# Ranking the ties of step 1 with a sign from ScalarE and one mask per tile

### What does this kernel compute?

```python
def _adj_from_feats(Xa, W1, W2, W3):
    logits = (Xa @ W1) @ W2 @ (Xa @ W3).T / TAU
    idx = jnp.argsort(-logits, axis=1)
    vals = jnp.take_along_axis(logits, idx, axis=1)
    csum = jnp.cumsum(jax.nn.softmax(vals, axis=1), axis=1)
    k_i = jnp.sum(csum < P_NUC, axis=1) + 1
    keep = ...            # the k_i first in sorted order
    return jax.nn.softmax(jnp.where(keep, logits, -jnp.inf), axis=1)

for s in range(STEPS):    # STEPS = 2
    A = _adj_from_feats(Xa, W1, W2, W3)
    Xf, Xb, Xa = Rf @ Xf, Rb @ Xb, A @ Xa
    Z = Z + (Xf @ U1[s] + Xb @ U2[s] + Xa @ U3[s])
```

### What does the change do?

In step 1, ScalarE writes the sign of threshold minus value (1, 0 or -1) in 16 bits into a buffer that lies over weights, one tile at a time. VectorE finds the ties, as 1/2048 each, counts them along the row in 16 bits, adds the sign to the count, and one mask keeps what is below the quota: values above the threshold are negative, ties hold their rank, values below are at 1 or more. The mass for the flags comes from the count of ties at the row's end. In step 1 the check of a pair's flags moves into the probe round, as it stands in step 0, and the pair is released behind that round. GpSimd adds a pair's product to z behind the next tiles' adjacency products of the same turn.

```diff
--- before.py
+++ after.py
@@ -126,6 +126,9 @@
         nbias = sb("nbias", [P, 2 * G4])
         zsum = sb("zsum", [P, 2 * G4])
         target = sb("target", [P, 2 * G4])
+        unit = sb("unit", [P, 2 * G4])
+        quota = sb("quota", [P, 2 * G4])
+        side = u3[:, :, :].rearrange("p a n -> p (a n)").bitcast(F16)
         low0 = sb("low0", [P, G4])
         cur = sb("cur", [P, 2 * G4, 2])
         lo = sb("lo", [P, 2 * G4, 2])
@@ -183,6 +186,9 @@
         s_zld = sem("z_loaded")
         s_out = [sem("out_stored0"), sem("out_stored1")]
         s_dve = sem("dve_chain")
+        s_set = sem("quad_settled")
+        s_u = sem("sides_ready")
+        s_side = sem("sides_used")
         s_fb = sem("branch_chain")
         s_ms = sem("constants_set")
         s_dms = sem("search_constants_set")
@@ -400,12 +406,12 @@
                 z_s(j)
             for k in range(NP - 1):
                 any_flag(NP + k)
-                for u in (2 * k - 2, 2 * k - 1):
-                    if u >= 0:
-                        z_a(u)
                 for j in (2 * k + LEAD, 2 * k + LEAD + 1):
                     if j < NT:
                         z_s(j)
+                if k < NP - 2:
+                    z_a(2 * k)
+                    z_a(2 * k + 1)
                 if k % 2 == 1 and k < NP - 3:
                     steps(NQ + 2 + k // 2)
             pool.wait_ge(s_em, 2 * NT - 3)
@@ -540,6 +546,14 @@
                 act.wait_ge(s_em, NT + t + 1)
                 act.wait_ge(s_za, NT + t)
                 act.activation(ta[:, :], pA[:, 0:D], ACT.Copy, scale=dinv[:, col(NT + t):col(NT + t) + 1]).then_inc(s_Ae, 1)
+
+            def sides(t):
+
+                act.wait_ge(s_set, t // G4 + 1)
+                if t > 0:
+                    act.wait_ge(s_side, t)
+                act.activation(side[:, :], ew_of(NT + t), ACT.Sign, bias=tf[:, col(NT + t):col(NT + t) + 1],
+                               scale=-1.0).then_inc(s_u, 1)
 
             def g_copy(t, psum):
                 if t == 0:
@@ -637,6 +651,12 @@
 
             for j in range(0, NT + LEAD, 2):
                 u = j - LEAD
+                if u >= 0:
+                    if u < NT - 2:
+                        sides(u)
+                        sides(u + 1)
+                    if u == NT - G4:
+                        sides(u + 2)
                 if j < NT:
                     if 0 < j < G4:
                         exps(NT + G4 + j)
@@ -652,6 +672,8 @@
                     kept_columns(NT + u + 1, 0, 4)
                     if u + 2 * G4 < NT:
                         exps(NT + u + 2 * G4 + 1)
+                    if u == NT - G4:
+                        sides(u + 3)
                     a_scaled(u + 1)
 
 
@@ -870,6 +892,35 @@
                 link(dve.scalar_tensor_tensor(em_of(T), tie, ties[:, c:c + 1], em_of(T), ALU.is_lt, ALU.mult,
                                               accum_out=kept[:, c:c + 1]))
 
+            def keep_ranked(T):
+
+                c, b = col(T), T % G4
+                tie = junk[:, :, :].rearrange("p a n -> p (a n)").bitcast(F16)
+                rank = low[:, 0:N // 2].bitcast(F16)
+                link(dve.tensor_scalar(tie, ew_of(T), tf[:, c:c + 1], 1.0 / N, ALU.is_equal, ALU.mult))
+                link(dve.tensor_tensor_scan(rank, tie, tie, 0.0, ALU.add, ALU.max))
+                dve.wait_ge(s_u, T - NT + 1)
+                dve.scalar_tensor_tensor(mass[:, c:c + 1], rank[:, N - 1:N], unit[:, c:c + 1], above[:, b:b + 1], ALU.mult, ALU.add)
+                link(dve.tensor_tensor(tie, rank, side[:, :], ALU.add))
+                dve.nop().then_inc(s_side, 1)
+                if T % NT >= 2 and T % NT < NT - 2 or T in (NT, NT + 1):
+                    dve.wait_ge(s_emu, NCH * (T - 1))
+                link(dve.scalar_tensor_tensor(em_of(T), tie, quota[:, c:c + 1], ew_of(T), ALU.is_lt, ALU.mult, accum_out=kept[:, c:c + 1]))
+
+            def flag_ranked(k):
+
+                T = 2 * k
+                C, B = parts(T, 2)
+                f = flags[:, k % 2, :]
+                link(dve.tensor_scalar(qa[:, B], tf[:, C], TOP, -BIG, ALU.is_gt, ALU.mult))
+                link(dve.tensor_tensor(mass[:, C], mass[:, C], qa[:, B], ALU.add))
+                link(dve.tensor_tensor(f[:, 0:2], mass[:, C], target[:, C], ALU.is_lt))
+                link(dve.tensor_tensor(f[:, 0:2], f[:, 0:2], short[:, C], ALU.mult))
+                dve.tensor_copy(f[:, 2:4], f[:, 0:2])
+                dve.tensor_copy(f[:, 4:6], f[:, 0:2])
+                link(dve.tensor_tensor(f[:, 6:7], f[:, 0:1], f[:, 1:2], ALU.add))
+                dve.nop().then_inc(s_fl, 1)
+
             def halve(T, chain):
 
                 link, mark, done, fresh = chain
@@ -953,6 +1004,10 @@
                     settle(cur, T, G4, main)
                 else:
                     settle(hi, T, G4, main)
+                    C = parts(T, G4)[0]
+                    dve.tensor_scalar(unit[:, C], tf[:, C], float(N), None, ALU.mult)
+                    link(dve.tensor_scalar(quota[:, C], ties[:, C], 1.0 / N, None, ALU.mult))
+                    dve.nop().then_inc(s_set, 1)
 
             def keep_pair(s, k):
 
@@ -1040,16 +1095,14 @@
                     more = q < NQ - 1
                     begin(T)
                     for h in range(2):
-                        keep_pair(s, k + h)
                         if s == 0:
-                            probe_round(s, T, half * h, lambda latest: check_pair(s, k + h, latest))
+                            keep_pair(s, k + h)
                         else:
-                            drop_ties(T - G4 + 2 * h, main)
-                            drop_ties(T - G4 + 2 * h + 1, main)
-                            check_pair(s, k + h)
+                            keep_ranked(T - G4 + 2 * h)
+                            keep_ranked(T - G4 + 2 * h + 1)
+                            flag_ranked(k + h)
+                        probe_round(s, T, half * h, lambda latest: check_pair(s, k + h, latest))
                         release_pair(s, k + h)
-                        if s == 1:
-                            probe_round(s, T, half * h)
                         if more:
                             row_max(T + G4 + 2 * h)
                         elif s == 0 and h == 1:
@@ -1064,9 +1117,9 @@
                     dve.nop()
                     fresh()
                 k = (S0 + NT) // 2 - 2
-                keep_pair(s, k)
-                keep_pair(s, k + 1)
                 if s == 0:
+                    keep_pair(s, k)
+                    keep_pair(s, k + 1)
                     inverse_sums()
                     qk_low(1, 2, qk_banks[0])
                     for h in range(2):
@@ -1075,15 +1128,16 @@
                     qk_low(1, 3, qk_banks[1])
                 else:
                     T = 2 * k
-                    drop_ties(T, main)
-                    drop_ties(T + 1, main)
+                    keep_ranked(T)
+                    keep_ranked(T + 1)
+                    flag_ranked(k)
+                    keep_ranked(T + 2)
                     check_pair(s, k)
                     release_pair(s, k)
-                    drop_ties(T + 2, main)
+                    keep_ranked(T + 3)
+                    flag_ranked(k + 1)
                     check_pair(s, k + 1)
-                    release_one(T + 2)
-                    drop_ties(T + 3, main)
-                    release_one(T + 3)
+                    release_pair(s, k + 1)
 
 
             def centre():
```

### What did one profiled run look like?

How to read it: one execution, slowest core, us unless ns; L and a number is a source line. 1 busy time by engine, 2 the same in 40 slices (tenths; PEclk the granted TensorE clock), 3 DMA queues, 4 the chain that set the end, 5 groups by cost and what they waited for, 6 DMA issues and landing times.

```text
span 1732.8 us, 13633 instructions
## 1 busy us (share of the span) xinstructions
PE 1174.0 (68%) x4548; PEld 813.5 (47%) x4548; DVE 1347.6 (78%) x2121; ACT 365.8 (21%) x1028; POOL 232.5 (13%) x140
## 2 busy tenths in 40 slices
PE   4788885974548899885875487504310739989888
PEld 2456664663437454333352345203200627777776
DVE  2798878774690694989899999989898757777776
ACT  3454442433112431002020202001000121111111
POOL 0000001101101101040100111010001410523321
PEclk9889997997779999987988798857665869999999
DMA  4023011102000102210101010200000000112110
GB/s 146 25 97 116 15 60 61 41 33 79 7 1 13 55 2 90 91 43 18 61 1 61 1 61 1 97 0 1 1 0 0 22 0 1 63 71 79 67 72 37
DMA packets 22566, 73.22 MB, mean 42 GB/s; under 512 B 2864, under 2 KB 10992, under 8 KB 16336
## 3 DMA queue, kind: packets, MB, share of 16 engines
q1 hardware_dynamic: 16192, 60.86, 10.2%
q10 hardware_dynamic: 4608, 6.29, 1.0%
q0 software_dynamic: 1680, 5.12, 0.9%
HBM read 63.87 MB, written 8.39 MB: 42 GB/s over the span
## 4 chain that ended last, share of the span: by engine, by line
DVE 59%; PE 19%; issue 12%; ACT 5%; POOL 2%; DVEq 1%; DMA 0%; ACTq 0%; POOLq 0%
DVE junk L788 17%; PE pM L1184 16%; DVE low L828 5%; DVE top L830 5%; DVE low L868 4%; DVE nmax L766 3%; DVE gz L1141 3%; DVE em L857 2%; DVE em L870 2%; DVE ew L1125 2%; PE pL L1184 2%; ACT ew L665 2%; DVE ew L1156 1%; DVE junk L869 1%; DVE junk L867 1%
## 5 line engine op out<-in xcount | busy, mean ns | idle before, releaser
L1292 PE MATMUL pM<-ident,em 128*128 128x128 f32 x448 | 67.3, 300 | 300.4 <-DVE dinv L1004 300.4
L1184 PE MATMUL pM<-g,adjb 128*128 128x512 f32 x512 | 225.1, 597 | 13.2 <-ACT tz L512 12.7
L788 DVE SCALAR_TENSOR_TENSOR junk<-ew,cur 128x2048 uint8<-128x2048 f32 x96 | 221.4, 2360 | 5.7 <-issue 4.9
L1292 PEld LDWEIGHTS pM<-ident,em 128*128 128x128 f32 x448 | 58.7, 155 | 313.3 <-DVE dinv L1004 306.9
L1184 PEld LDWEIGHTS pM<-g,adjb 128*128 128x128 f32 x512 | 97.9, 192 | 134.5 <-issue 133.0
L1184 PE MATMUL pM<-r,emt 128*128 128x256 f32 x512 | 130.4, 411 | 11.2 <-ACT emt L520 11.2
L1184 PE MATMUL pM<-xc,adjb 128*128 128x257 f32 x512 | 125.0, 400 | 7.1 <-ACT ew L474 4.8
L1184 PE MATMUL pM<-xc,emt 128*128 128x256 f32 x512 | 121.7, 392 | 9.6 <-ACT emt L520 8.6
L1184 PE MATMUL pM<-g,em 128*128 128x257 f32 x512 | 115.5, 382 | 14.8 <-DVE em L1132 14.8
L1184 PE MATMUL pM<-r,adjb 128*128 128x258 f32 x512 | 115.2, 382 | 10.3 <-DVEq L1153 10.3
L1184 PEld LDWEIGHTS pM<-r,emt 128*128 128x128 f32 x512 | 104.5, 208 | 34.6 <-issue 7.8
(11 more groups left out here) (255 smaller groups left out, 1987.9 us busy)
## 6 DMA issues: line engine op xcount, KB each, us to landing
adjb<-in_adjt SPq DMA_DIRECT2D x48, 1024.0 KB, 4.8
pu_spill<-pub ACTq DMA_DIRECT2D x16, 256.0 KB, 2.2
pub<-pu_spill SPq DMA_DIRECT2D x16, 256.0 KB, 5.1
r<-in_x SPq DMA_DIRECT2D x1, 2048.0 KB, 8.6
z_spill<-aux POOLq DMA_DIRECT2D x16, 128.0 KB, 2.1
xc<-z_spill POOLq DMA_DIRECT2D x1, 2048.0 KB, 9.6
g<-in_x SPq DMA_DIRECT2D x1, 2048.0 KB, 10.5
out_x<-ew ACTq DMA_DIRECT2D x16, 128.0 KB, 1.7
```

Source lines behind the costliest of these rows:

```text
L788: passes.append(mark(dve.scalar_tensor_tensor(like_ew(junk[:, t % 2, :], t), ew_of(t), cur[:, col(t), 0:1], ew_of(t), ALU.is_ge, ALU.mult, ...
L1184: return pe.matmul(out, lhs, rhs, start=(k == 0), stop=(k == n - 1))
L1292: ins = pe.transpose(pT[1 - c % 2][:, m * P:(m + 1) * P], columns(em_of(T), T, i), ident[:, :])
```

### How fast was the old version?

| | |
|---|---|
| time, median of 3 runs | 1738.67 us (1732.69 to 1739.23) |
| the profiled execution: time, span | 1734.67 us, 1732.8 us |
| VectorE (DVE) busy | 1347.6 us, 78% |
| TensorE (PE) busy | 1174.0 us, 68% |
| ScalarE (ACT) busy | 365.8 us, 21% |
| GpSimd (POOL) busy | 232.5 us, 13% |
| chain that ended last | DVE 59%, PE 19%, issue 12%, ACT 5% |

### What happened to the run time?

New time over old: 1.0031, so close to no change.

The changed kernel takes 1744.53 us (median of 20 runs, 1736.14 to 1749.14) against 1738.53 us before (20 runs): a ratio of 1.0031, 95% interval 1.0021 to 1.0041. The profiled execution after has a span of 1744.3 us, before 1732.8 us.

What follows compares the result with a forecast made beforehand. The prediction took VectorE to bound step 1, so what it is spared counts in full: 28.8 + 22 - 5 - 5 = 41 us, 1738.7 - 41 = 1698 us, between 1684 and 1714.

Steps and rivals of the forecast that it cites:

- The masks of 12 tiles: Step 1, first three quads: the full mask of every tile, some 2.4 us each, is removed; 28.8 us saved.
- 22 us from checks hidden behind probe passes: Step 1's pair checks: moved behind the third probe pass, read while two passes still run; 22 us saved.
- 5 us for row maxima that wait for logits: Step 1: pairs are released one probe round later, so row maxima may wait for logits; 5 us lost.
- Small operations, 5 us: Step 1: a one-column product per tile, two operations per quad, a longer flag chain, about 0.17 us each; 5 us lost.
- the rival that I named: Step 1: in-order ScalarE reaches a pair's signs only after scaling the two tiles before; about 1755 us, slower given 0.03.
- Nothing in the last quad: Step 1's last quad: no gain, as TensorE and the chain of releases held it 53 us behind the first release.

### Why was the prediction wrong?

Forecast were 41 us less, measured were 6 us more (1738.53 to 1744.53 us). The main cause is the place of the flags. In the kernel before, a pair's flags are made behind two first masks, and GpSimd's sum of them over the partitions runs under the ranking of the pair's ties. The change takes those masks away and reads the flags from the count of ties, so they come at the end of the ranking with nothing left to hide the sum. The kernel before, with nothing but its flags moved there, went from 1740.84 to 1792.22 us. The changed kernel hides a part of that under three probe passes. When what still hung on the late flags was taken out (the check of four pairs that have nothing to retry, their late release, and, for all pairs but the first, GpSimd's additions behind the sum), it took 1724.48 us, 20 us under the changed kernel. This gain is not all the price of the move: 14.6 us are the four checks, which the kernel before paid too, and which the forecast had hidden.

In the profiled executions 48 us lie between forecast and measurement (41 us less, and 7.1 us more in the search and the tail): 22 us are the checks, 9.7 us the tail, 6.3 us slower probe passes, 6.0 us a late sign and 4.8 us row maxima that wait for logits; the small operations took about 1 us less than forecast.

Step by step, in step 1's search up to the first release of the last quad, which fell from 607.1 to 604.5 us only:

- **The masks of 12 tiles, 28.8 us: right.** VectorE is busy 21.1 us less there; the rest is spent on what follows.
- **22 us from checks hidden behind probe passes: this step failed.** I took the check's 3.6 to 3.8 us from the kernel before and held it against two passes that, as I put it, still run. In the program's order the fourth pass is issued behind the check, so only the third can run under it: 6 x 2.35 = 14 us at most, by estimate, even with old flags. And that number is what is left when the flags are old. From new flags it is 6.2 us to the start of the sum, 1.45 us for it, and 3.9 us until VectorE goes on, 11.5 us, against three passes of 2.35 us. The hold was 4.25 us, where it was 3.60 us for the same pair before. Over all pairs the checks cost as before: 14.6 us in four pairs and 3.6 us in the last quad, against 18.5 us in five. Gain: none. Step 0 of the kernel before, where the check already stood in the probe round, could have told: there the fourth pass was held six times, 16.3 us in all.
- **5 us for row maxima that wait for logits: 9.8 us, for another reason.** I put it on the late release. With the check of four pairs left out and these released ahead of the probe round, row maxima waited 26.4 us; with GpSimd's additions put ahead of its sum as well, 1.1 us. What gates the logits is GpSimd: after the sum it needs 7.1 to 7.7 us until its next addition, ScalarE's scaling waits for that, and TensorE's transposes for the scaling. Taking out the four checks alone gave nothing back: the waits for logits rose from 9.8 to 26.3 us and the kernel took 1747.62 us.
- **Small operations, 5 us: not measured by themselves; two terms were missing.** The probe passes of step 1 take 227.2 us in place of 221.0 us: passes that run beside GpSimd's additions take some 2.7 us in place of 2.35 us. And the rival that I named, a sign that comes late because ScalarE works in order, came true once: 6.0 us at the first pair. Neither was taken out by a run of its own. Of the measured -2.6 us, -28.8 + 0 + 9.8 + 6.3 + 6.0 make -6.7 us, which leaves about 4 us for the small operations: a remainder that takes in all that is left, not a test of the sum.
- **Nothing in the last quad: wrong by 9.7 us (54.4 to 64.1 us).** I saw that the last tile's sign waits on ScalarE, and took it to be covered by TensorE's work on the tiles before. But the last flags wait for that sign (14.5 us), and behind them come the sum, the check (10.8 us until the release) and GpSimd's addition for the product before. With the sign of the last tile issued early the kernel took 1738.34 us, 6.2 us less; the rest of the 9.7 us was not taken apart. With the last check out as well it took 1739.12 us: TensorE then stood still 14.5 us for that addition behind the sum.

That VectorE bounds the stage was right, and was the trap: it bounds it as long as others' work stays covered by it, and the change took the cover away.

The search's -2.6 us and the tail's +9.7 us make +7.1 us, near the +6.0 us of the medians.

### What carries over to other kernels?

A wait of 3.6 us in a profile may be the uncovered end of a chain of 11 us; before an operation that starts such a chain is moved, follow the chain from its start (here flags, sum, check) and count what runs over it now and after. Look also at what stands behind the same operation in the other engine's order: here additions that had nothing to do with the flags gated the next tiles' logits. What is taken off the bounding engine is gained only as far as nothing else was running under it.

### What did the hardware show?

GpSimd pays for each change between its sum over the partitions and plain additions. The trace after has 30 configuration instructions at the line of its 16 sums (duration min/median/max in ns), two ahead of each sum but the one that follows another sum directly, and idle time behind them:

```profile
L358 POOLq MODIFY_POOL_CONFIG  x30: 6/11/42, 155.2 to 1369.8; - x30
L358 POOL PARTITION_ALL_REDUCE flagi<-flags x16: 475/1418/2473, 161.6 to 1375.6; - x16
```

In step 1 after the change 5.6 to 5.9 us lie between the last of these and the sum, and 7.1 to 7.7 us between the sum and an addition that has its data; where two sums follow each other without an addition between them, once in step 0, the second started 0.27 us behind its flags. The Trainium skill, page "GPSIMD Engine Reference", section 2.1 (Instruction dispatch), says that the first call to a freshly loaded kernel pays some 6 us for loading code, with no visible instruction; the trace agrees with 5.6 to 5.9 us, and shows that it is paid again at each sum that follows an addition, and more on the way back.

VectorE's passes with two operands in SBUF take 2.62 and 2.71 us in place of 2.34 us while GpSimd adds beside them (the trace after):

```profile
1061.73 3.29 POOL L374 TENSOR_TENSOR xc<-xc,tz 128x256 f32<-128x256 f32 x2 [1.07 <-ACT tz L518]
...
1061.90 2.62 DVE L810 SCALAR_TENSOR_TENSOR junk<-ew,cur 128x2048 uint8<-128x2048 f32 x1
...
1064.45 2.71 DVE L810 SCALAR_TENSOR_TENSOR junk<-ew,cur 128x2048 uint8<-128x2048 f32 x1
...
1067.10 2.34 DVE L810 SCALAR_TENSOR_TENSOR junk<-ew,cur 128x2048 uint8<-128x2048 f32 x1
```

In the kernel before a 16-bit operation that took 1.23 us elsewhere took 9.71 us beside GpSimd's addition of 9.32 us:

```profile
1323.70 1.23 DVE L869 TENSOR_TENSOR junk<-low,junk 128x2048 f16<-128x2048 f16 x1
...
1346.12 9.32 POOL L419 TENSOR_TENSOR g<-g,beta 128x4096 f32<-128x4096 f32 x1
1346.82 9.71 DVE L869 TENSOR_TENSOR junk<-low,junk 128x2048 f16<-128x2048 f16 x1
```

The Trainium skill, page "GPSIMD Engine Reference", section 1 (Specifications), says that the two engines share their way to SBUF and contend where VectorE has two SBUF inputs; these rows agree.
